# One queue for the early loads, all of W2 behind the first rows, and an early table load

## The chip, the cores and the metric

The kernel runs on all 8 cores of one Trainium2 chip, each core with its own eighth of the batch and no exchange between cores. The time is that of the slowest core on the device, in microseconds (us). A core has TensorE (matmuls), VectorE (DVE in rows), ScalarE (ACT), GpSimd (POOL) and SyncE (SP), which here only issues DMAs; all engines run their own instruction streams in order and wait for each other by semaphores.

## The reference

512 examples, 39 fields. Each field looks up a row of 16 floats in its own table, which gives `e` of (512, 39, 16). Two layers of a compressed interaction network follow, then a small MLP:

```python
def _cin_layer(x0, xk, W, b):
    out = jnp.einsum('bhd,bmd,shm->bsd', xk, x0, W) + b[None, :, None]
    return jax.nn.relu(out)
x1 = _cin_layer(x0, x0, W1, b1)      # W1 (128, 39, 39)
x2 = _cin_layer(x0, x1, W2, b2)      # W2 (128, 128, 39)
z = jnp.concatenate([x1.sum(axis=-1), x2.sum(axis=-1)], axis=-1)
h = jnp.concatenate([z, dense_ctx], axis=1)
h = jnp.maximum(h @ W_top1 + b_top1, 0.0)
h = jnp.maximum(h @ W_top2 + b_top2, 0.0)
y = h @ W_top3
```

All is float32. W2 is the largest input of a core, 2.5 MB.

## The kernel before, in words

A core owns 64 examples, cut into three parts of 16, 16 and 32 examples. Example and coordinate together make 1024 columns, 256 for each of the first two parts and 512 for the last.

Loading. SyncE asks for the ids (line 286), then for the first three of ten pieces of W2 (`EARLY = 3`, line 290), waits until the rows of part 0 have landed (semaphore `gathered[0]`), and asks for the other seven pieces and for b1 and b2 (lines 291, 292). ScalarE asks for `select`, the two halves of the first layer's weights `w1_fwd` and `w1_bwd`, and `fold` (lines 500 to 503). GpSimd waits for the ids, adds the table offsets (line 309) and issues the gathers (line 313): five for part 0, five for part 1 once part 0 is turned, ten for part 2 later, some of them between its other work.

Front of the work. VectorE clears `x_split` (line 352), casts `select` (354), adds the two halves of the weights (357), subtracts three pieces of W2 from their rounded copies (`w2_low_piece`, 361), then masks the gathered rows of part 0 (`set_apart(0)`, 370). TensorE turns these rows so that fields are on the partitions (`turn(0)`, 576), ScalarE and VectorE split the result into a rounded part and the rest (512, 378), TensorE repeats fields by a matmul with `select` (591), VectorE multiplies (`product`, 388) and TensorE sums with the weights (`layer1`, 601), seven steps of this for each part. `finish_x1` (394) adds b1 and clips; it waits for b1 and b2. Behind the last product but ahead of `finish_x1(0)` VectorE masks the rows of part 1, since `APART1_AT = 6`.

Rounded and rest. The second layer multiplies in three matmuls (lines 641, 642, 645) with rounded copies of x1 and W2 and their rests. So each of the ten pieces of W2 needs a cast by ScalarE (`w2_high_piece`, 507) and a subtraction by VectorE (`w2_low_piece`, 361). Three of each came before `set_apart(0)` and `x_high_part(0)`; ScalarE did its other seven after `first_factor(0)`, VectorE did its other seven one after each group of the second layer.

Second layer. 4 pairs of column tiles, 10 groups of four fields, 2 halves: 80 groups of three matmuls. Each result is scaled by x0 and added, by VectorE (420) or by ScalarE (537) and GpSimd (335). The first layer of parts 1 and 2 runs between these groups (`layer1_behind`). Then the MLP (654, 719, 727, 732) and the store (302).

TensorE's program waited for the first piece of W2 before `turn(0)`; `WARM` is zero, so `keep_warm` issues nothing.

Of the kernel before, what the change touches and what calls it, by code (L numbers as in the profile page):

```python
# [71 lines left out]
GROUPS = -(-M // MG)  # L72
# [15 lines left out]
SCALED_RING = 6    # L88
APART1_AT = 6  
EARLY = 3  # L90

H1, H2 = 512, 256
O1, O2 = H1 // P, H2 // P
# [19 lines left out]
def build(nc, args, out):  # L113
# [4 lines left out]
    with ExitStack() as ctx:  # L118
        def sb(name, shape, dt=F32):
            return ctx.enter_context(nc.sbuf_tensor(name, shape, dt))  # L120

        def sem(name):
            return ctx.enter_context(nc.semaphore(name))


        select_raw = sb("select_raw", [X_ROWS, REPS * L1_ROWS + MP])
        select_sb = sb("select_sb", [X_ROWS, REPS * L1_ROWS + MP], F32R)
        fold_sb = sb("fold_sb", [P, MASK[SIZES[-1]].stop])
# [39 lines left out]
        h1 = sb("h1", [P, O1, BC])  # L168
        h2 = sb("h2", [P, O2, BC])
        y_sb = sb("y_sb", [1, BC])  # L170

        banks = ctx.enter_context(nc.psum_tensor("banks", [P, 8, BANK], F32))
        x1_bank = banks[:, 0, :]
# [10 lines left out]
        fold_in = sem("fold_in")  # L184
# [5 lines left out]
        rows_ready = sem("rows_ready")  # L190
        gathered = [sem(f"gathered{c}") for c in range(CHUNKS)]
        apart_ready = sem("apart_ready")
        x_cleared = sem("x_cleared")
        select_ready = sem("select_ready")
        w1_ready = sem("w1_ready")
# [88 lines left out]
        @block.sync  # L284
        def _(sp):
            sp.dma_start(ids_sb[:], ids.rearrange("p (k n) -> p k n", k=2)).then_inc(ids_in, 16)
            for n in range(GROUPS):
                if n == EARLY:
                    sp.wait_ge(gathered[0], 16 * FH[0])
                sp.dma_start(w2_raw[:, pieces(n)], w2[:, pieces(n)]).then_inc(w2_in[n], 16)  # L290
            sp.dma_start(b1_sb[:], b1).then_inc(small_in, 16)
            sp.dma_start(b2_rep[:], bass.AP(b2.tensor, 0, [[0, P], [1, S]])).then_inc(small_in, 16)
            sp.wait_ge(gathered[LAST], 16 * FH[LAST])
            sp.dma_start(dense_sb[:], dense_t).then_inc(mlp_in, 16)
            sp.dma_start(wt1_z_sb[:], wt1_z.rearrange("(k p) n -> p k n", p=P)).then_inc(mlp_in, 16)
            sp.dma_start(wt1_d_sb[:], wt1_d).then_inc(mlp_in, 16)
            sp.dma_start(wt2_sb[:], wt2.rearrange("(k p) n -> p k n", p=P)).then_inc(mlp_in, 16)
            sp.dma_start(bt2_sb[:], bass.AP(bt2.tensor, 0, [[1, P], [P, O2]]), allow_slow_non_contiguous=True).then_inc(mlp_in, 16)
            sp.dma_start(wt3_sb[:], bass.AP(wt3.tensor, 0, [[1, P], [P, O2]]), allow_slow_non_contiguous=True).then_inc(mlp_in, 16)

            sp.wait_ge(y_ready, 1)
            sp.dma_start(out.rearrange("b o -> o b"), y_sb[:]).then_inc(y_out, 16)
            sp.wait_ge(y_out, 16)
# [45 lines left out]

        @block.vector  # L350
        def _(dve):
            nc.vector.memset(x_split[:].bitcast(F32), 0.0).then_inc(x_cleared, 1)
            dve.wait_ge(select_in, 16)
            nc.vector.tensor_copy(select_sb[:], select_raw[:]).then_inc(select_ready, 1)
# [4 lines left out]
            def w2_low_piece(n):  # L359
                dve.wait_ge(w2_high_ready, n + 1)  # L360
                nc.vector.tensor_tensor(w2_low[:, pieces(n)], w2_raw[:, pieces(n)], w2_high[:, pieces(n)].bitcast(F32),  # L361
                                        ALU.subtract).then_inc(w2_low_ready, 1)
# [18 lines left out]
            def product(c, j):  # L381
                n, rep = c * L1_TILES + j, c * REPS + 1 + j
                dve.wait_ge(first_ready, c + 1)
                dve.wait_ge(rep_made, rep + 1)
                factor = rep_bank_of(c, 1 + j)
                if n >= PROD_RING:
                    dve.wait_ge(prod_used, n - PROD_RING + 1)
                nc.vector.tensor_tensor(prod[:, n % PROD_RING, 0:WIDTH[c]], first[:, COLS[c]], factor, ALU.mult  # L388
                                        ).then_inc(prod_ready, 1)
# [66 lines left out]
                    if at == X1_AT[c] + 2:  # L456
                        pool_x1(c)

            for n in range(EARLY):
                w2_low_piece(n)  # L460
            set_apart(0)
            x_low_part(0)
            for j in range(L1_TILES):
                product(0, j)
                if j == APART1_AT:
                    set_apart(1)
            finish_x1(0)
# [29 lines left out]

        @block.scalar
        def _(act):
            act.dma_start(select_raw[:], select).then_inc(select_in, 16)  # L500
            act.dma_start(w1_fwd_sb[:], w1_fwd).then_inc(w1_in, 16)
            act.dma_start(w1_bwd_sb[:], w1_bwd).then_inc(w1_in, 16)
            act.dma_start(fold_sb[:], fold).then_inc(fold_in, 16)

            def w2_high_piece(n):
                act.wait_ge(w2_in[n], 16)
                nc.scalar.copy(w2_high[:, pieces(n)], w2_raw[:, pieces(n)]).then_inc(w2_high_ready, 1)  # L507
# [39 lines left out]
                    if at == X1_AT[c]:  # L547
                        x1_high_part(c)

            for n in range(EARLY):  # L550
                w2_high_piece(n)
            x_high_part(0)
            first_factor(0)
            for n in range(EARLY, GROUPS):
                w2_high_piece(n)
            copy_scalars(0)
            x1_high_part(0)
# [10 lines left out]
        def _(pe):  # L568
# [118 lines left out]
                for _ in range(count):  # L687
                    nc.tensor.matmul(spare_bank[:, 0:P], w2_raw[:, 0:P], w2_raw[:, 0:P], start=True, stop=True)

            pe.wait_ge(w2_in[0], 16)  # L690
            keep_warm(WARM[0])
            pe.wait_ge(fold_in, 16)
            turn(0)
# [121 lines left out]
```

## Time and profile before

| | |
|---|---|
| median of 3 runs | 124.83 us (124.72 to 124.96) |
| the profiled execution | 124.65 us |
| span of its slowest core (5) | 122.9 us |
| spans of the cores | 119.2 to 122.9 us |
| TensorE matmuls busy | 96.3 us (78%) |
| VectorE busy | 79.7 us (65%) |
| ScalarE busy | 56.8 us (46%) |
| GpSimd busy | 70.7 us (58%) |
| bytes moved by DMA | 5.26 MB |

The chain that ended last is put down to TensorE for 66% of the span, to VectorE for 18% and to DMA for 8%. Busy shares are averages over stages: TensorE does nothing in the first 15 us and is nearly always busy after. The page's picture of the span in 40 slices shows it:

```profile
PE   0000076999809997999999999879999999996793
DMA  1994199500000011290000000000000000000000
```

### The profile page before, as it was taken

The page shows a single profiled execution, that of the slowest core. Times are in us where ns is not written, and L with a number is a line of the kernel's source. Part 1 is how long each engine was busy: PE and PEld are TensorE (multiplying, and loading weights), DVE is VectorE, ACT ScalarE, POOL GpSimd, SP SyncE. Part 2 cuts the span into 40 slices and gives each one's busy share as a digit, 9 for nine tenths or more (in the row PEclk, how much of TensorE's full clock was granted, in tenths as well). Part 3 has the DMA queues.
Part 4 walks back from the last instruction along what each step waited for, and adds up shares of the span by engine and source line. Part 5 has one row for each costly group of instructions (what it writes and reads, how often), then busy time and mean ns, then how long its engine had stood idle before and what let it go on. Part 6 is the DMA issues. An engine that isn't in the chain of part 4 may idle for free.

```text
span 122.9 us, 1625 instructions; the slowest of 8 cores (119.2 to 122.9 us)
## 1 busy us (share of the span) xinstructions
PE 96.3 (78%) x470; PEld 76.0 (62%) x470; DVE 79.7 (65%) x219; ACT 56.8 (46%) x188; POOL 70.7 (58%) x65
## 2 busy tenths in 40 slices
PE   0000076999809997999999999879999999996793
PEld 0000075888507875798656777558888888885691
DVE  2100914365175989989897366399998799896201
ACT  0422216622643156336972734937776887730000
POOL 0078108617732879965484775693888979980000
PEclk9999999999996899999999999999999999998555
DMA  1994199500000011290000000000000000000000
GB/s 37 268 244 140 20 256 247 88 3 11 5 3 5 1 8 5 23 317 20 0 0 0 0 0 3 0 0 0 8 0 0 3 0 0 0 0 0 0 0 0
DMA packets 4423, 5.26 MB, mean 43 GB/s; under 512 B 1564, under 2 KB 2652, under 8 KB 4415
## 3 DMA queue, kind: packets, MB, share of 16 engines
q1 hardware_dynamic: 3254, 3.73, 11.5%
q10 hardware_dynamic: 521, 1.28, 3.5%
q0 software_dynamic: 640, 0.17, 2.1%
q8 instruction: 3, 0.05, 0.2%
q14 instruction: 5, 0.04, 0.1%
HBM read 5.17 MB, written 0.00 MB: 42 GB/s over the span
## 4 chain that ended last, share of the span: by engine, by line
PE 66%; DVE 18%; DMA 8%; issue 5%; ACT 1%; ACTq 1%; DVEq 0%
PE banks L645 14%; PE banks L641 13%; PE banks L642 12%; PE banks L601 11%; DMA w_bwd_sb<-in_w_bwd 8%; DVE acc L420 5%; PE banks L576 5%; PE banks L591 3%; PE banks L727 3%; DVE w_low L361 2%; DVE emb_apart L370 2%; DVE prod L388 2%; PE banks L654 2%; PE banks L719 2%; DVE x_low L399 1%
## 5 line engine op out<-in xcount | busy, mean ns | idle before, releaser
L335 POOL TENSOR_TENSOR part<-part,scaled 128x512 f32<-128x512 f32 (+1 forms) x34 | 44.1, 1298 | 20.2 <-ACT scaled L537 17.3
L537 ACT ACTIVATE scaled<-banks,x 128x128 f32<-128x128 f32 x133 | 37.1, 375 | 23.5 <-PE banks L645 22.6
L420 DVE SCALAR_TENSOR_TENSOR acc<-banks,x,acc 128x128 f32<-128x128 f32 x131 | 36.1, 341 | 3.9 <-PE banks L645 3.9
L641 PE MATMUL banks<-w_high,x_high 128*128 128x512 f32 (+1 forms) x80 | 32.7, 408 | 0.5 <-ACT x_high L524 0.5
L645 PE MATMUL banks<-w_high,x_low 128*128 128x512 f32 (+1 forms) x80 | 31.7, 396 | 0.8 <-DVE x_low L399 0.8
L642 PE MATMUL banks<-w_low,x_high 128*128 128x512 f32 (+1 forms) x80 | 31.5, 393 | 0.0
L313 POOL DMA_INDIRECT emb<-in_tables,rows_sb x20 | 19.7, 987 | 13.4 <-PE banks L576 5.6
L601 PE MATMUL banks<-prod,w_sb 117*128 117x256 f32 (+1 forms) x42 | 17.9, 518 | 4.6 <-DVE prod L388 4.4
L576 PE MATMUL banks<-fold_sb,emb_apart 128*40 128x16 f32 (+1 forms) x96 | 7.4, 229 | 15.7 <-DVE emb_apart L370 15.6
L641 PEld LDWEIGHTS banks<-w_high,x_high 128*128 128x128 f32 x80 | 15.3, 192 | 5.3 <-issue 1.2
L645 PEld LDWEIGHTS banks<-w_high,x_low 128*128 128x128 f32 x80 | 15.2, 190 | 4.5 <-DVE x_low L399 1.2
L576 PEld LDWEIGHTS banks<-fold_sb,emb_apart 128*40 128x40 f32 x96 | 7.0, 163 | 16.5 <-issue 15.9
L642 PEld LDWEIGHTS banks<-w_low,x_high 128*128 128x128 f32 x80 | 15.3, 192 | 3.0 <-issue 0.2
L388 DVE TENSOR_TENSOR prod<-first,banks 117x256 f32<-117x256 f32 (+1 forms) x21 | 10.4, 504 | 7.4 <-issue 4.2
L591 PE MATMUL banks<-x_split,select_sb 104*117 104x256 f32 (+1 forms) x24 | 13.3, 579 | 1.1 <-DVE x_split L378 1.1
L601 PEld LDWEIGHTS banks<-prod,w_sb 117*128 117x128 f32 x42 | 8.2, 221 | 8.1 <-issue 5.6
L537 ACT ACTIVATE part<-banks,x 128x128 f32<-128x128 f32 x32 | 9.0, 381 | 6.0 <-PE banks L645 6.0
L507 ACT CAST w_high<-w_raw 128x512 fp32r<-128x512 f32 (+1 forms) x10 | 5.5, 608 | 6.9 <-DMA w_raw<-in_w 6.9
L361 DVE TENSOR_TENSOR w_low<-w_raw,w_high 128x512 fp32r<-128x512 f32 (+1 forms) x10 | 7.5, 768 | 0.0
L591 PEld LDWEIGHTS banks<-x_split,select_sb 104*117 104x117 f32 x24 | 5.0, 224 | 3.6 <-issue 2.8
L420 DVE SCALAR_TENSOR_TENSOR acc<-banks,x,b_rep 128x128 f32<-128x128 f32 x8 | 2.8, 346 | 4.8 <-PE banks L645 4.7
L357 DVE TENSOR_TENSOR w_sb<-w_fwd_sb,w_bwd_sb 117x896 f32<-117x896 f32 x1 | 1.1, 1093 | 5.8 <-issue 5.8
(43 smaller groups left out, 65.1 us busy)
## 6 DMA issues: line engine op xcount, KB each, us to landing
w_raw<-in_w SPq DMA_DIRECT2D x9, 256.0 KB, 4.3
wt_z_sb<-in_wt_z SPq DMA_DIRECT2D x1, 512.0 KB
wt_sb<-in_wt SPq DMA_DIRECT2D x1, 512.0 KB
w_fwd_sb<-in_w_fwd ACTq DMA_DIRECT2D x1, 409.5 KB
w_bwd_sb<-in_w_bwd ACTq DMA_DIRECT2D x1, 409.5 KB
select_raw<-in_select ACTq DMA_DIRECT2D x1, 396.5 KB
emb<-in_tables,rows_sb POOLq DMA_INDIRECT x20
w_raw<-in_w SPq DMA_DIRECT2D x1, 192.0 KB
```

Of the source, the lines that this page charges most:

```text
L313: nc.gpsimd.indirect_dma_start(out=emb[:, n, :], out_offset=None, in_=tables, in_offset=bass.IndirectOffsetOnAxis(ap=rows_sb[:, n:n + 1], ...
L335: nc.gpsimd.tensor_tensor(part[:, t, 0:width], part[:, t, 0:width], scaled[:, (n - 1) % SCALED_RING, 0:width], ALU.add).then_inc(part_adde ...
L361: nc.vector.tensor_tensor(w2_low[:, pieces(n)], w2_raw[:, pieces(n)], w2_high[:, pieces(n)].bitcast(F32), ALU.subtract).then_inc(w2_low_re ...
L388: nc.vector.tensor_tensor(prod[:, n % PROD_RING, 0:WIDTH[c]], first[:, COLS[c]], factor, ALU.mult).then_inc(prod_ready, 1)
L420: nc.vector.scalar_tensor_tensor(acc[:, odd, t, :], src, scalar, b2_rep[:] if opens and k == 0 else acc[:, odd, t, :], ALU.mult, ALU.add). ...
L537: last = nc.scalar.mul(dst[:, k * S:(k + 1) * S], l2_dst(bank)[:, k * S:(k + 1) * S], x0[:, t, m:m + 1])
L576: last = nc.tensor.matmul(turned(c)[:, d * E[c]:(d + 1) * E[c]], emb_apart[:, c, :, d], fold_sb[:, FOLD[E[c]]], start=True, stop=True)
L591: nc.tensor.matmul(rep_bank_of(c, i), select_sb[:, i * L1_ROWS:(i + 1) * L1_ROWS], x_split[:, COLS[c]], start=True, stop=True).then_inc(re ...
L601: nc.tensor.matmul(x1_bank[:, 0:WIDTH[c]], w1_sb[:, j, :], prod[:, n % PROD_RING, 0:WIDTH[c]], start=(j == 0), stop=(j == L1_TILES - 1)).t ...
L641: nc.tensor.matmul(dst, x1_high[:, tile], w2_high[:, cols], start=True, stop=False)
L642: nc.tensor.matmul(dst, x1_high[:, tile], w2_low[:, cols], start=False, stop=False)
L645: nc.tensor.matmul(dst, x1_low[:, tile], w2_high[:, cols], start=False, stop=True).then_inc(l2_made, 1)
```

## The change

SyncE's program now asks for the ids, `select`, `fold` and both halves of W1, then waits for the rows of part 0, then asks for all ten pieces of W2 (`LOADS_EARLY = 0`). ScalarE's program issues no DMA; it begins with a copy of one zero element to a place nobody reads, so that its table is loaded ahead of it. VectorE sets that zero first. The three early pieces of `w2_high` move behind `first_factor(0)`, and the three of `w2_low` go behind products 3, 4 and 5 of part 0. TensorE no longer waits for the first piece of W2. `EARLY` is still 3 and still says which piece follows which group of the second layer.

```diff
+LOADS_EARLY = 0
+W2_LOW_AT = (3, 4, 5)
...
             sp.dma_start(ids_sb[:], ids.rearrange("p (k n) -> p k n", k=2)).then_inc(ids_in, 16)
+            sp.dma_start(select_raw[:], select).then_inc(select_in, 16)
+            sp.dma_start(fold_sb[:], fold).then_inc(fold_in, 16)
+            sp.dma_start(w1_fwd_sb[:], w1_fwd).then_inc(w1_in, 16)
+            sp.dma_start(w1_bwd_sb[:], w1_bwd).then_inc(w1_in, 16)
             for n in range(GROUPS):
-                if n == EARLY:
+                if n == LOADS_EARLY:
                     sp.wait_ge(gathered[0], 16 * FH[0])
                 sp.dma_start(w2_raw[:, pieces(n)], w2[:, pieces(n)]).then_inc(w2_in[n], 16)
...
         def _(dve):
+            nc.vector.memset(zero[:], 0.0).then_inc(zero_set, 1)
...
-            for n in range(EARLY):
-                w2_low_piece(n)
             set_apart(0)
             x_low_part(0)
             for j in range(L1_TILES):
                 product(0, j)
+                if j in W2_LOW_AT:
+                    w2_low_piece(W2_LOW_AT.index(j))
                 if j == APART1_AT:
                     set_apart(1)
...
         def _(act):
-            act.dma_start(select_raw[:], select).then_inc(select_in, 16)
-            act.dma_start(w1_fwd_sb[:], w1_fwd).then_inc(w1_in, 16)
-            act.dma_start(w1_bwd_sb[:], w1_bwd).then_inc(w1_in, 16)
-            act.dma_start(fold_sb[:], fold).then_inc(fold_in, 16)
...
-            for n in range(EARLY):
-                w2_high_piece(n)
+            act.wait_ge(zero_set, 1)
+            nc.scalar.copy(act_first[:], zero[:])
             x_high_part(0)
             first_factor(0)
-            for n in range(EARLY, GROUPS):
+            for n in range(GROUPS):
                 w2_high_piece(n)
...
-            pe.wait_ge(w2_in[0], 16)
             keep_warm(WARM[0])
```

## Rows read from the trace of the kernel before

**Rows 1.** Spans of the cores, with each core's mean granted clock.

```profile
core 0: 120.4 us, clock 0.954
...
core 2: 122.5 us, clock 0.941
...
core 5: 122.9 us, clock 0.945
...
core 7: 122.3 us, clock 0.949
```

**Rows 2.** Chain of waits of core 5, its start: start us, us, what.

```profile
1.73 9.32 DMA w_bwd_sb<-in_w_bwd
...
12.11 1.09 DVE w_sb L357
...
15.01 0.41 DVE emb_apart L370
15.56 2.41 PE banks L576 x32
```

**Rows 3.** SyncE's timeline, cores 7 and 5: start us, us, engine, line, what.

```profile
17.66 0.43 SPq L291 DMA_DIRECT2D b_sb<-in_b  x1
...
17.22 0.43 SPq L291 DMA_DIRECT2D b_sb<-in_b  x1
```

**Rows 4.** Timeline of GpSimd and VectorE, cores 5 (first four) and 7.

```profile
5.92 0.50 POOL L309 TENSOR_TENSOR rows_sb<-ids_sb 128x20 int32<-128x20 int32 x1 [5.47 <-DMA ids_sb<-in_ids]
...
11.69 0.94 POOL L313 DMA_INDIRECT emb<-in_tables,rows_sb  x1 [0.27 <-issue]
...
13.12 1.89 DVE L361 TENSOR_TENSOR w_low<-w_raw,w_high 128x512 fp32r<-128x512 f32 x3
...
23.07 0.94 POOL L313 DMA_INDIRECT emb<-in_tables,rows_sb  x1 [0.27 <-issue]
...
5.61 0.52 POOL L309 TENSOR_TENSOR rows_sb<-ids_sb 128x20 int32<-128x20 int32 x1 [5.16 <-DMA ids_sb<-in_ids]
...
11.40 1.66 POOL L313 DMA_INDIRECT emb<-in_tables,rows_sb  x1 [0.27 <-issue]
...
14.47 0.89 DVE L370 TENSOR_TENSOR emb_apart<-emb,fold_sb 128x320 f32<-128x320 f32 x2 [0.42 <-DMA emb<-in_tables,rows_sb]
```

**Rows 5.** Busy time by stretch, core 5; last three columns: granted clock, DMA share, GB/s.

```profile
0.00:5.92 5.92, 0.00 (x0) 0.00 (x0) 1.17 (x2) 1.28 (x1) 0.21 (x5) 1.00 0.57 147
...
15.00:16.00 1.00, 0.44 (x7) 0.47 (x8) 0.81 (x3) 0.00 (x0) 0.00 (x0) 1.00 0.83 205
...
20.00:22.00 2.00, 1.63 (x5) 1.28 (x5) 1.07 (x3) 2.00 (x5) 1.46 (x3) 1.00 0.98 262
...
20.00:25.00 5.00, 4.63 (x16) 3.77 (x16) 2.56 (x7) 3.47 (x7) 3.21 (x4) 1.00 0.66 132
```

**Rows 6.** The page's DMA queues: packets, MB, share; and SyncE's wait for the store.

```profile
q0 software_dynamic: 640, 0.17, 2.1%
...
SPq L118 <- DMA out_y<-y_sb: 0.9, 1, 0.9
```

**Rows 7.** Timeline of ScalarE and VectorE, core 5, before the second layer.

```profile
2.20 0.90 ACTq L503 DMA_DIRECT2D fold_sb<-in_fold  x1
...
19.84 3.63 ACT L507 CAST w_high<-w_raw 128x512 fp32r<-128x512 f32 x7
...
25.51 0.89 DVE L370 TENSOR_TENSOR emb_apart<-emb,fold_sb 128x320 f32<-128x320 f32 x2 [0.32 <-DMA emb<-in_tables,rows_sb]
...
26.32 0.48 DVE L394 TENSOR_SCALAR x<-banks,b_sb 128x256 f32<-128x256 f32 x1
```

**Rows 8.** Stretch 30 to 31 of core 2; longest waits of VectorE, cores 7 and 0.

```profile
30.00:31.00 1.00, 1.00 (x4) 0.72 (x3) 0.36 (x2) 0.00 (x0) 0.70 (x1) 0.50 0.09 8
...
DVE acc L420 <- PE banks L645: 8.5, 11, 3.3
...
DVE acc L420 <- PE banks L645: 4.5, 9, 0.9
```

More of the change, by code:

```diff
@@ L170, in build @@
         y_sb = sb("y_sb", [1, BC])
+        zero = sb("zero", [1, 1])
+        act_first = sb("act_first", [1, 1])
         banks = ctx.enter_context(nc.psum_tensor("banks", [P, 8, BANK], F32))
@@ L192, in build @@
         apart_ready = sem("apart_ready")
+        zero_set = sem("zero_set")
         x_cleared = sem("x_cleared")
```

## The prediction

> **What bounds the kernel now.** I read the spans of the cores first, because the time is that of the slowest one. Core 5 needs 122.9 us, core 2 122.5, core 7 122.3, and core 0 only 120.4 [rows 1]. The profiled execution took 124.65 us, so 1.75 us lie around core 5's span; the median of the three runs, 124.83, lies 0.18 above it. The sum below is made on the profiled execution.
>
> Second, the chain of waits, read from its start. On core 5 nothing of TensorE is on it before 15.56 us: until 11.05 the chain waits for the second half of the first layer's weights, then VectorE adds these halves, subtracts three pieces for `w2_low`, masks the gathered rows (`emb_apart`), and only then does TensorE turn them [rows 2]. The queries by engine say how much of this is VectorE's fault. On core 5 the rows had landed well before they were masked. SyncE is a clock for that: it issues seven pieces and then b1 after the same landing. On core 7 VectorE began the masking at 14.47 straight after a wait for the rows, so they landed at about 14.4, and b1 was issued at 17.66, 3.3 later; core 5 issued b1 at 17.22, so its rows had landed at 13.9 [rows 3, 4]. Core 5 therefore loses 1.0 us at this place to VectorE (masking at 14.93 to 15.01); core 7 loses nothing there, it stood idle 0.42 us for the rows [rows 4].
>
> What sets the landing of the rows is a chain of its own: the ids, asked for at 0.74, release GpSimd only at 5.92 (5.61 on core 7), then an addition of 0.50, then five gathers 1.21 apart [rows 4]. The ids are 20 KB. Up to 5.92 us the core moved 147 GB/s on average [rows 5], 0.87 million bytes: about as much as the ids with the whole of `select` and `w1_fwd` (396.5 and 409.5 KB in the page's list of issues), which come from ScalarE's queue. The ids share each DMA engine with these far larger packets.
>
> **The change part by part, and its sum.**
>
> *The ids alone at the head of one queue.* With every other early load behind them in the same queue, the ids have only their own packets before them. GpSimd's 640 packets of one row each took 2.1% of 16 engines' 122.9 us, 65 ns each [rows 6]; 128 packets of ids over 16 engines are 8 x 65 ns = 0.5 us from the start of the flow at about 2.0. I add 0.8 for the completion, so they land at 3.3. The bounds: the nearest small transfer is the output, whose wait is 0.9 us behind an issue of 0.27, so 0.74 + 1.2 + 0.5 = 2.4 at the earliest; at the latest 5.9, as before. I take 3.3, and the gathers start 2.6 us earlier on core 5 and 2.3 on core 7. The five gathers keep their duration, and from the ids to the last landing they keep core 5's 13.9 - 5.9 = 8.0 and core 7's 14.4 - 5.6 = 8.8: rows landed at 11.3 and 12.1.
>
> *The other loads in that queue.* SyncE issues four more DMAs; ScalarE's four ran from 0.74 to 2.20 + 0.90 [rows 7], 2.4 us, so SyncE is done at about 3.6; nothing else of SyncE is due before the rows land. The four and the ids are 1.27 MB (1.30 million bytes); at the 262 GB/s of a stretch in which SyncE's queue alone carried the W2 stream [rows 5] that is 5.0 us, so the last lands at about 7.5 instead of 11.05, and VectorE's addition of 1.09 ends near 8.7, before the rows at 11.3. Cost and gain: nothing, hidden behind the gathers; without that cover each us later would count in full. *The Trainium skill, "DMA: Bandwidth & Descriptors", section "Issuing engines are not separate DMA queues", says that DMAs of all issuing engines run on the same 16 DMA engines and that several issuers only save issue time. Read plainly it speaks against any gain in the landing of the loads as a whole; if it held for the ids as well, the sum would be that of the second rival below. No row of before shows one queue alone in this stretch.*
>
> *VectorE's three pieces leave the front.* They took 1.89 us [rows 4]. On core 5, 1.0 of that was in the way, on core 7 nothing. Masking so starts at 11.35 instead of 14.93 on core 5, 3.6 earlier, and at 12.15 instead of 14.47 on core 7, 2.3 earlier.
>
> *All of W2 behind the rows.* Before, three of ten pieces were there early. Now 2.56 million bytes, b2's 64 KB and the rows of the second part flow after the landing: 2.66 million bytes at 262 GB/s are 10.2 us. The flow started about 1.4 us after core 5's landing (205 GB/s in 15 to 16 [rows 5]), so it ends 11.6 after the landing: at 22.9 on core 5 and 23.7 on core 7, and b1 and b2 with it. `finish_x1(0)`, which waits for b1 and b2, stood at 26.32 on core 5 [rows 7], 11.4 after its masking began; carried along it would come at 22.7, and on core 7 (11.4 after 12.15) at 23.6. So the stream is late by 0.2 on the one and by 0.1 on the other. ScalarE's ten casts wait for the pieces; seven took 3.63 us back to back [rows 7], 0.52 each, against a piece each 1.0 us, so it ends half a us behind the last piece and holds `x1_high` by no more than 0.3.
>
> *The pieces of `w2_low` between products 3 to 5.* Three subtractions of 1.89 / 3 = 0.63 [rows 4] go between products. VectorE is not full there, 2.56 us busy from 20 to 25 [rows 5], so I charge half of one, 0.3 us for `finish_x1`; bounds nothing and the whole 1.89.
>
> *The second part's rows.* This is the term I am least sure of. The last gather of it was issued at 23.07 on core 5 and masking waited for it until 25.51 [rows 4, 7]. Carried along it lands at 21.9 (about 22.7 on core 7), now in the W2 stream, which ends at 22.9 (23.7), and beside the three subtractions. Bounds: no cost, if gathers aren't held; or they land with the end of the stream and 1.4 later, 2.4 in all. For the second effect one row is near: core 7's gather beside the weight addition and the first piece took 1.66 us instead of 0.94 [rows 4], 0.7 longer. I take 1.1 over the carried time on core 5, in which the costs of the two paragraphs before are hidden, since all of them hold the same `finish_x1`. Core 7's rows come later against its stream's end, which leaves less of the tail to them: 0.5 there, my choice between nothing and 1.1. *The Trainium skill, "SBUF — State Buffer", "Who interferes with whom", states that a VectorE instruction with two SBUF inputs contends with a GpSimd instruction that reads SBUF. A gather reads its offsets there; by that rule the products, which read PSUM, are harmless, and the three subtractions would each hold a gather. That is the third rival, with a result of its own.*
>
> *ScalarE's table load, the zero and the dropped wait of TensorE.* The load was the one ScalarE instruction before 5.92 us, 1.28 us long [rows 5], off the chain, and will sit in ScalarE's idle time before the first rows are turned; 1.28 us if that cover were gone. The one-element memset stands ahead of VectorE's clearing, behind which VectorE waits for `select` anyway. TensorE's wait for the first piece of W2 was over long before 15. Together nothing.
>
> *The sum.* Core 5: 122.9 - 3.6 + 1.1 = 120.4. Core 7: 122.3 - 2.3 + 0.5 = 120.5. Core 2, with 122.5, I take to gain like core 7 or a little more: 120.6. The slowest ends near 120.6, 2.3 us less: 124.65 - 2.3 = 122.35, and 122.5 beside the median. I name 122.6, since a delay on any one of eight cores lengthens the whole.
>
> **The rivals.** *A stretch of low clock moves (slower).* Core 2's granted clock was 0.50 from 30 to 32, 1.2 GHz, and its VectorE waited there. The same wait is 3.3 us on core 7, and on core 0 none longer than 0.9 [rows 8]. That is most of what parts the cores. TensorE's busy stretches now start 2.3 to 3.6 earlier on each core, beside thinner product work. If this makes the slowest core wait a second time for 3.3 us, its span is 120.6 + 3.3 + 0.5 = 124.4 and the time 126.2; the point from which it decides is a loss of 2.3 on one core. For it: nothing of the kernel aligns these stretches. Against: core 7 has its long wait already. *The opposite:* no core has a long wait; then the spans are those of core 0's kind, 120.4 - 1.9 = 118.5 to 119.2, and the time 121.0. *The one queue does not bring the ids sooner:* the rows land as before, core 5 gains its 1.0 and pays 0.5 to 1.1, core 7 pays 0.3: 122.6 as the slowest span, time 124.4, between no change and a little faster. Against it: the ids' 5 us for 20 KB. *The second part's rows come late:* three gathers held by 0.7 each and the stream's tail, 2.4 instead of 1.0: 124.0.
>
> **How the numbers follow.** The forecast case has 0.48; the late second part 0.14; ids not sooner 0.12; a long low-clock wait 0.13; none at all 0.13. The likeliest is 122.6. The range takes in the cases of 121.0, 124.0 and 124.4: 120.9 to 124.7, which leaves out the low-clock rival and little more. A difference under 0.2% (0.25 us) can't be told from none by this measurement. Faster: 0.48 + 0.14 + 0.13 and half of the ids' case, 0.81; same 0.06; slower 0.13.
>
> **What would show it.** Right: the addition of the ids near 3.3 to 3.6, masking near 11.3 to 12.2, TensorE's first matmul near 12 to 12.8, the weight addition over before 9, W2 flowing from about 13 to 23.5, `finish_x1(0)` near 24. Wrong: the ids still landing after 5; VectorE waiting over 1.5 us for the second part's rows, or `finish_x1` for b1 and b2; gathers of the second part lasting 1.6 instead of 0.94; a core whose VectorE waits over 3 us for matmuls near 28 to 32 and again later.

## The result, and the profile after

The changed kernel takes 123.11 us (median of 4 runs, 122.78 to 123.57) against 124.89 (124.72 to 125.39) of the kernel before, timed beside it. The ratio is 0.985, 95% interval [0.981, 0.990]: faster by 1.5%. The profiled execution took 123.13 us around a slowest span of 121.3, the same 1.8 us around it as before. Some executions of any kernel here are longer at a lower recorded clock on one half of the chip; the ratios leave them out. Two spans with their mean granted clock, to be read beside [rows 1]:

```profile
core 5: 118.4 us, clock 0.956
core 6: 121.3 us, clock 0.929
```

In this execution core 5, the slowest before, gained 4.5 us and is now the fastest. Core 6 had 121.1 us before and 121.3 now: it sets the end, though it gained nothing. Which core is slowest changes between executions of the changed kernel (6, 4, 5, and 2 beside 5 in its four runs). Over all eight the mean span went from 121.0 to 120.1. So the slowest span fell by 1.6 while the average core gained only 0.9, and two questions follow: what the front of the work gained, and who took part of it back.

The front, on core 5. The timeline (start us, us, engine, line, what, idle before it with its releaser) answers [rows 3, 4, 7]:

```profile
2.97 0.22 POOL L318 TENSOR_TENSOR rows_sb<-ids_sb 128x20 int32<-128x20 int32 x1 [2.52 <-DMA ids_sb<-in_ids]
...
9.79 1.09 DVE L367 TENSOR_TENSOR w_sb<-w_fwd_sb,w_bwd_sb 117x896 f32<-117x896 f32 x1 [2.66 <-DMA w_bwd_sb<-in_w_bwd]
11.07 5.14 SPq L299 DMA_DIRECT2D w_raw<-in_w  x10
11.15 0.89 DVE L380 TENSOR_TENSOR emb_apart<-emb,fold_sb 128x320 f32<-128x320 f32 x2 [0.28 <-DMA emb<-in_tables,rows_sb]
...
19.31 0.94 POOL L322 DMA_INDIRECT emb<-in_tables,rows_sb  x1 [0.27 <-issue]
...
23.81 0.90 DVE L380 TENSOR_TENSOR emb_apart<-emb,fold_sb 128x320 f32<-128x320 f32 x2 [1.90 <-DMA emb<-in_tables,rows_sb]
24.62 0.48 DVE L404 TENSOR_SCALAR x<-banks,b_sb 128x256 f32<-128x256 f32 x1
```

The ids release GpSimd at 2.97 instead of 5.92. SyncE, which waits for the rows of part 0, starts the W2 stream at 11.07, and the masking follows at 11.15, 3.8 us earlier than before. The rows of part 1 are the weak spot: the last gather is issued at 19.31 and VectorE still waits until 23.81, 4.50 us later, where before it was 2.44 (25.51 less 23.07). `finish_x1(0)` comes at 24.62 instead of 26.32. Averaged over the cores it moved from 26.29 to 24.58.

What comes behind it got longer. From `finish_x1(0)` to the end of the span a core needed 94.7 us on average before (93.7 to 96.6) and needs 95.5 after (93.8 to 96.3). So 1.7 were gained at the front and 0.8 given back. Core 6 shows where. Its stretches (us, then busy time and count of PE, PEld, DVE, ACT and POOL, granted clock, DMA share, GB/s) and the TensorE and the VectorE operation that waited:

```profile
24.88 2.42 PE L582 MATMUL banks<-fold_sb,emb_apart 128*40 128x16 f32 x32 [1.12 <-DVE emb_apart L380]
...
26.00:28.00 2.00, 2.00 (x21) 1.87 (x21) 0.63 (x2) 0.43 (x2) 1.70 (x2) 0.50 0.08 4
...
30.00:32.00 2.00, 2.00 (x8) 1.71 (x7) 0.72 (x2) 1.54 (x6) 1.53 (x2) 0.50 0.10 8
...
33.08 0.35 DVE L430 SCALAR_TENSOR_TENSOR acc<-banks,x,b_rep 128x128 f32<-128x128 f32 x1 [2.36 <-PE banks L651]
```

Core 0 of the kernel before, in the same stage:

```profile
28.00:30.00 2.00, 2.00 (x18) 1.75 (x17) 0.64 (x3) 0.37 (x1) 1.39 (x3) 1.00 0.05 4
```

The granted clock is 0.50, 1.2 GHz, from about 25.7 to 32.5, and VectorE waits 2.36 us for a result of the second layer. Before, only core 2 had such a stretch here [rows 8]. After, all eight cores have it: the clock falls between 25 and 27 and comes back between 29 and 32.5, and VectorE's wait is 1.1 to 2.7 us on all of them. The opposite happened on cores 5 and 7: they waited 3.2 and 3.3 us before and do not in this execution, which is why core 5 gained 2.8 us behind `finish_x1(0)` too.

Not all of this belongs to the change. A second profile of the same kernel (changed_again below) has the same means, 24.50 for `finish_x1(0)` and 95.7 behind it, but there cores 5 and 7 do wait 3.2 and 3.3 us, the stretch at 1.2 GHz is on seven cores and not on core 7, core 7 ends last with 121.4 us, and core 6 is the fastest with 118.7. So the gain at the front and the loss behind it are the change's; which core pays it isn't.

Last, the chain of waits of core 6 (start us, us, what), to be read beside [rows 2]:

```profile
2.52 8.19 DMA w_bwd_sb<-in_w_bwd
...
12.47 2.41 PE banks L582 x32
...
20.12 4.12 DMA emb<-in_tables,rows_sb
```

TensorE's first matmul moved to 12.47. The second half of W1 still stands at the head of the chain, as before, and the landing of part 1's rows (20.12 to 24.24) is a new link.

### The profile page after: what moved, and what is told of

Read it like the earlier page. It is cut to its first block, busy times and chain, and to the rows that moved or that the text cites. A ratio compares the mean times of both kernels' runs of the same rounds, so it can differ in the third digit from the quotient of the medians.

```text
span 121.3 us, 1627 instructions; the slowest of 8 cores (118.4 to 121.3 us)
## 1 busy us (share of the span) xinstructions
PE 98.4 (81%) x470; PEld 77.0 (63%) x470; DVE 81.3 (67%) x220; ACT 57.2 (47%) x189; POOL 69.9 (58%) x65
## 4 chain that ended last, share of the span: by engine, by line
PE 60%; DVE 17%; DMA 10%; issue 6%; POOL 3%; SPq 1%; ACT 1%; DVEq 0%
PE banks L647 13%; PE banks L651 12%; PE banks L648 12%; PE banks L607 8%; DMA w_bwd_sb<-in_w_bwd 7%; PE banks L582 5%; DVE acc L430 5%; DMA emb<-in_tables,rows_sb 3%; POOL emb L322 3%; PE banks L732 3%; DVE emb_apart L380 3%; DVE prod L398 2%; PE banks L597 2%; PE banks L660 2%; PE banks L724 2%
## 5 line engine op out<-in xcount | busy, mean ns | idle before, releaser
L543 ACT ACTIVATE scaled<-banks,x 128x128 f32<-128x128 f32 x133 | 37.2, 375 | 22.9 <-PE banks L651 22.1
L647 PE MATMUL banks<-w_high,x_high 128*128 128x512 f32 (+1 forms) x80 | 33.3, 416 | 0.5 <-ACT x_high L530 0.5
L607 PE MATMUL banks<-prod,w_sb 117*128 117x256 f32 (+1 forms) x42 | 18.4, 527 | 3.1 <-DVE prod L398 3.1
L651 PEld LDWEIGHTS banks<-w_high,x_low 128*128 128x128 f32 x80 | 15.5, 194 | 4.6 <-DVE x_low L409 1.2
L371 DVE TENSOR_TENSOR w_low<-w_raw,w_high 128x512 fp32r<-128x512 f32 (+1 forms) x10 | 9.2, 920 | 0.0
L518 ACT CAST x_split<-banks 40x256 fp32r<-40x256 f32 (+1 forms) x3 | 1.3, 436 | 14.1 <-PE banks L582 14.1
```

Source lines behind the costliest of these rows:

```text
L543: last = nc.scalar.mul(dst[:, k * S:(k + 1) * S], l2_dst(bank)[:, k * S:(k + 1) * S], x0[:, t, m:m + 1])
L607: nc.tensor.matmul(x1_bank[:, 0:WIDTH[c]], w1_sb[:, j, :], prod[:, n % PROD_RING, 0:WIDTH[c]], start=(j == 0), stop=(j == L1_TILES - 1)).t ...
L647: nc.tensor.matmul(dst, x1_high[:, tile], w2_high[:, cols], start=True, stop=False)
L651: nc.tensor.matmul(dst, x1_low[:, tile], w2_high[:, cols], start=False, stop=True).then_inc(l2_made, 1)
```

## The experiments

Twelve kernels were run. All diffs but the first are against the changed kernel. The ratio is to the kernel before, timed on the same chip. The changed kernel was timed again only beside low_out_of_products, rows1_after_mask and w2_second_half_held (as changed_again); the others are compared with it by their ratios.

### Halves of the change

**one_queue_only**: the kernel before with the four loads behind the ids in SyncE's queue, and nothing else.

```diff
+            sp.dma_start(select_raw[:], select).then_inc(select_in, 16)
+            sp.dma_start(fold_sb[:], fold).then_inc(fold_in, 16)
+            sp.dma_start(w1_fwd_sb[:], w1_fwd).then_inc(w1_in, 16)
+            sp.dma_start(w1_bwd_sb[:], w1_bwd).then_inc(w1_in, 16)
...
-            act.dma_start(select_raw[:], select).then_inc(select_in, 16)
-            act.dma_start(w1_fwd_sb[:], w1_fwd).then_inc(w1_in, 16)
-            act.dma_start(w1_bwd_sb[:], w1_bwd).then_inc(w1_in, 16)
-            act.dma_start(fold_sb[:], fold).then_inc(fold_in, 16)
```

> The kernel before with all early loads in SyncE's queue (ids, select, fold, both halves of W1), the three early pieces of W2 behind them, and nothing else changed. Theory A (the gain comes from the ids at the head of their queue, but it needs VectorE's pieces out of the way): the ids land near 3 us and the rows near 11.3, but VectorE's three subtractions now wait for pieces of W2 that land last, near 11 to 12.5, so masking starts at 13.3 to 14.3 instead of 14.0 to 15.1; time 123.9 to 124.7. Rival B (the ids alone bring the whole gain): masking near 11.5 to 12, time 122.9 to 123.3.

Measured: 125.69 us median, 124.61 the lowest of 4 runs, beside 125.33 of the kernel before (124.67 the lowest of 25). The four lie too far apart for a ratio (124.61 to 131.02), so this kernel is read by its timeline alone, here core 5's:

```profile
2.86 0.22 POOL L313 TENSOR_TENSOR rows_sb<-ids_sb 128x20 int32<-128x20 int32 x1 [2.41 <-DMA ids_sb<-in_ids]
...
12.62 2.08 DVE L365 TENSOR_TENSOR w_low<-w_raw,w_high 128x512 fp32r<-128x512 f32 x3
14.62 0.89 DVE L374 TENSOR_TENSOR emb_apart<-emb,fold_sb 128x320 f32<-128x320 f32 x2
```

The ids come at 2.86 by this edit alone. Yet the masking (13.40 to 15.02 over the cores, 13.88 to 15.12 before) hardly moves, as the W1 addition ends late and the three subtractions stand behind it.

**w2_behind_only**: the changed kernel with these four loads issued by ScalarE again.

```diff
-            sp.dma_start(select_raw[:], select).then_inc(select_in, 16)
-            sp.dma_start(fold_sb[:], fold).then_inc(fold_in, 16)
-            sp.dma_start(w1_fwd_sb[:], w1_fwd).then_inc(w1_in, 16)
-            sp.dma_start(w1_bwd_sb[:], w1_bwd).then_inc(w1_in, 16)
...
+            act.dma_start(select_raw[:], select).then_inc(select_in, 16)
+            act.dma_start(w1_fwd_sb[:], w1_fwd).then_inc(w1_in, 16)
+            act.dma_start(w1_bwd_sb[:], w1_bwd).then_inc(w1_in, 16)
+            act.dma_start(fold_sb[:], fold).then_inc(fold_in, 16)
```

> The changed kernel with the four loads issued by ScalarE as before, so only W2 and its pieces are moved. Theory A (two queues share the engines, so the ids are slow whether or not W2 is beside them): ids at 4.5 to 5.5 us, rows at 13 to 14, masking at 13.1 to 14.2, the rows of part 1 late by 1.5 to 2.5 us as in the changed kernel; time 124.3 to 125.3, no gain. Rival B (the three pieces of W2 in the way of the rows made the gain): ids near 3 to 3.5, masking near 11.5, time 122.9 to 123.4.

Measured: 125.53 us, ratio 1.000 [0.996, 1.003]. Core 5's timeline:

```profile
5.68 0.52 POOL L314 TENSOR_TENSOR rows_sb<-ids_sb 128x20 int32<-128x20 int32 x1 [5.23 <-DMA ids_sb<-in_ids]
...
14.02 0.89 DVE L376 TENSOR_TENSOR emb_apart<-emb,fold_sb 128x320 f32<-128x320 f32 x2 [3.83 <-DMA emb<-in_tables,rows_sb]
```

Now VectorE is free 3.83 us early and waits for rows that land as late as before. The two edits need each other: the ids alone leave VectorE in the way, the subtractions alone leave the rows late. This kernel also pays for the moved stream: part 1's rows now meet it, are masked 4.5 to 4.9 us behind their last issue, and `finish_x1(0)` comes at 27.3 to 28.0, on average 1.3 us later than before. No W2 traffic runs in the first 12 us of this kernel and the ids still take until 5.68, so it is the loads of the other queue that hold them.

### Where the rows of part 1 lose their time

**rows1_at_once**: GpSimd no longer waits until part 0 is turned.

```diff
-            pool.wait_ge(x_turned, 1)
```

> The changed kernel, with the five gathers of part 1 issued straight behind those of part 0 instead of after part 0 is turned. Theory A (after the change the late rows of part 1, landing 4.1 to 4.5 us behind their last issue inside the W2 stream, hold VectorE and TensorE by 1.8 to 2.5 us, and TensorE's clock falls in this wait): rows 1 land near 17, VectorE masks them straight behind product 6, TensorE has no wait before it turns part 1, and the low-clock stretch near 26 to 31 is shorter or gone; time 119.5 to 121.8. Rival B (W2's stream, b1 and b2 behind it, ends no earlier and is the real bound of finish_x1): finish_x1(0) stays at 24 to 24.5 with a wait for DMA b1 or b2, and the time at 122.3 to 123.2. Rival C (the low clock is not caused by this wait): finish_x1 comes at 23 but the same stretch of low clock follows; 121.5 to 122.5.

Measured: 125.02 us, ratio 0.998 [0.995, 1.001]: the gain of the change is gone. The spans fall apart:

```profile
core 1: 123.1 us, clock 0.951
...
core 7: 117.2 us, clock 0.953
```

The first cast of ScalarE, on core 1 and then on core 7:

```profile
17.90 0.36 ACT L517 CAST x_split<-banks 40x256 fp32r<-40x256 f32 x1 [15.68 <-remote]
...
14.51 0.37 ACT L517 CAST x_split<-banks 40x256 fp32r<-40x256 f32 x1 [12.29 <-PE banks L581]
```

On core 1 ScalarE's first cast starts at 17.90, though TensorE's 32 turning matmuls start at 12.63 and run 2.39 us, so 2.9 us pass with nothing of this core's records to fill them; the releaser is told as "remote". Core 3 loses 2.8 us in the same way (cast at 17.77), cores 0 and 2 lose 2.3 and 2.0, and cores 4 to 7 nothing. The mean span over its ten runs, 119.84, is the better for the earlier rows (120.25 over the four of the changed kernel), and the slowest core is the worse. Why the cast is held stays open.

**w2_second_half_held**: pieces 5 to 9 of W2, b1 and b2 are asked for only when the rows of part 1 have landed. It was run once.

```diff
             for n in range(GROUPS):
...
+                if n == 5:
+                    sp.wait_ge(gathered[1], 16 * FH[1])
```

> The changed kernel, with pieces 5 to 9 of W2, b1 and b2 asked for only once the rows of part 1 have landed. Theory E (the W2 stream holds the rows of part 1): they land 2.2 to 2.6 us behind the issue of their last gather, as part 0's do, near 21.5, instead of 4.1 to 4.5; ScalarE and finish_x1(0) then wait for the held pieces and for b1 and b2 until about 27 to 28, so the time is 125 to 127. Rival F (the subtractions of VectorE hold them): still 4 us or more behind the last issue.

Measured: 127.19 us. Core 5's timeline:

```profile
19.47 0.94 POOL L324 DMA_INDIRECT emb<-in_tables,rows_sb  x1 [0.27 <-issue]
...
21.98 0.89 DVE L382 TENSOR_TENSOR emb_apart<-emb,fold_sb 128x320 f32<-128x320 f32 x2
...
29.10 0.48 DVE L406 TENSOR_SCALAR x<-banks,b_sb 128x256 f32<-128x256 f32 x1 [6.23 <-DMA b_rep<-in_b]
```

and a stretch of it:

```profile
20.00:22.00 2.00, 2.00 (x7) 1.64 (x6) 1.91 (x5) 0.00 (x0) 0.41 (x1) 1.00 0.07 5
```

beside the same stretch of core 5 of the changed kernel:

```profile
20.00:22.00 2.00, 2.00 (x7) 1.66 (x6) 1.82 (x4) 1.41 (x3) 0.25 (x1) 1.00 1.01 285
```

With the DMA engines at a share of 0.07 the last gather, issued at the same time, has landed by 21.98, at most 2.5 us after its issue; with them at 1.01 it takes 4.5. The W2 stream is the cause. Over the eight cores it is 2.4 to 2.5 us here against 4.1 to 4.7 in the changed kernel. The time of the whole is lost elsewhere: b1 and b2, at the end of the held stream, keep `finish_x1(0)` waiting for 6.23 us.

How the stream holds the rows is seen in the packets. The gathers run in queue q0, the W2 stream in q1. Core 5 of the changed kernel, packets, MB and share from 14.5 to 19.5, in which all five gathers of part 1 are issued, and then from 19.5 to 23:

```profile
q1 hardware_dynamic: 687, 1.26, 96.2%
...
q1 hardware_dynamic: 723, 0.78, 78.5%
q0 software_dynamic: 160, 0.04, 9.4%
```

In the first 5 us not one packet of the gathers is recorded, though the first gather was issued at 14.46; all 160 move in the next 3.5 us, the last of them with the last of the stream, between 22.5 and 23. With the stream held, the first packets of part 1 are recorded from 16.5 on and those of the last gather at 21 to 22.

**low_out_of_products**: the three subtractions go behind the products and `set_apart(1)`.

```diff
-                if j in W2_LOW_AT:
-                    w2_low_piece(W2_LOW_AT.index(j))
...
+            for n in range(EARLY):
+                w2_low_piece(n)
```

> The changed kernel, with the three w2_low subtractions behind x1_low_part(0) instead of between products 3 to 5. Theory E (the W2 stream on the shared DMA engines holds the rows of part 1): masking of part 1 stays at 23.4 to 24.3, and the time rises by 0.5 to 1.5 us, since the subtractions of 0.68 each now stand ahead of the second layer. Rival F (the subtractions hold the gathers): masking of part 1 at 21.5 to 22.5, and the time falls or stays.

Measured: 122.83 us, ratio 0.978 [0.972, 0.983]. Core 5's timeline:

```profile
19.31 0.94 POOL L322 DMA_INDIRECT emb<-in_tables,rows_sb  x1 [0.27 <-issue]
...
24.06 0.89 DVE L380 TENSOR_TENSOR emb_apart<-emb,fold_sb 128x320 f32<-128x320 f32 x2 [2.17 <-DMA emb<-in_tables,rows_sb]
```

Without the subtractions between the products the rows land no sooner and the gathers last 0.94 as before. They cost nothing that the times show, neither where the change put them nor where this kernel put them; the 0.5 to 1.5 us that I expected did not appear.

**changed_again**, the changed kernel once more on the chip of this group, gives the measure: 123.09 us, ratio 0.982 [0.977, 0.986]. VectorE's longest waits on its cores 5 and 7 are those that the first profile of the changed kernel did not have:

```profile
32.68 0.35 DVE L430 SCALAR_TENSOR_TENSOR acc<-banks,x,b_rep 128x128 f32<-128x128 f32 x1 [3.18 <-PE banks L651]
...
32.51 0.35 DVE L430 SCALAR_TENSOR_TENSOR acc<-banks,x,b_rep 128x128 f32<-128x128 f32 x1 [3.25 <-PE banks L651]
```

> The changed kernel once more, on the chip of the three others of this group, so that they are compared with it on one chip. Expected 0.983 to 0.988 of the kernel before; ids at 2.5 to 3.1 us, masking of part 1 at 23.4 to 24.3, clock 1.2 GHz from about 26 to 30 on most cores.

**rows1_after_mask**: GpSimd starts part 1's gathers when part 0 is masked, about 2 us sooner.

```diff
-            pool.wait_ge(x_turned, 1)
+            pool.wait_ge(apart_ready, APART)
```

> The changed kernel, with the gathers of part 1 released when part 0 is masked (the semaphore apart_ready) instead of when it is turned, about 2.1 us earlier. Theory A (the late rows of part 1 hold the front): masking of part 1 near 21.6 to 22.8, and a time 1 to 2 us under the changed kernel. Rival D (gathers in flight beside TensorE's first turning hold ScalarE, as seen on cores 0, 1 and 3 when they went out at once: ScalarE began its cast of part 0 2.3 to 2.9 us after TensorE's last turning matmul): the same hold on those cores, first cast of x_split at 16 to 18 us there, and a time of 124.5 or more.

Measured: 123.03 us, ratio 0.984 [0.979, 0.990]. The last gather is issued 1.5 to 2.3 us sooner than in changed_again, but the masking of part 1, at 22.9 to 23.6 against 23.5 to 23.9, comes only 0.4 sooner on average. Core 5's gather queue from 15.5 to 19.5 and then from 19.5 to 22.5, and its masking:

```profile
q0 software_dynamic: 64, 0.02, 5.1%
...
q0 software_dynamic: 96, 0.02, 5.4%
...
23.06 0.89 DVE L380 TENSOR_TENSOR emb_apart<-emb,fold_sb 128x320 f32<-128x320 f32 x2 [0.31 <-DMA emb<-in_tables,rows_sb]
```

The five gathers went out from 12.10 to 16.96, and their packets still trickle until 22 to 22.5, where the stream ends. On the six cores that wait for the rows, these are masked 5.9 to 6.1 us behind the last issue, where it was 4.3 to 4.6 in changed_again. So the stream adds no fixed delay to a gather: the rows come in near the stream's end, almost whenever they were asked for.

The mean span over its runs is 119.0, 1.4 below changed_again's, and still the time is the same, since one core sets it:

```profile
core 1: 117.3 us, clock 0.967
...
core 7: 121.1 us, clock 0.943
```

Core 7's stretches:

```profile
30.00:32.00 2.00, 1.48 (x7) 0.87 (x5) 0.00 (x0) 0.98 (x4) 1.06 (x2) 1.00 0.05 4
...
36.00:38.00 2.00, 2.00 (x6) 1.60 (x5) 0.65 (x3) 1.14 (x4) 0.17 (x1) 0.50 0.02 4
```

and its timeline:

```profile
32.52 0.35 DVE L430 SCALAR_TENSOR_TENSOR acc<-banks,x,b_rep 128x128 f32<-128x128 f32 x1 [3.22 <-PE banks L651]
```

This is the long wait that cores 5 and 7 had before the change and in changed_again: 3.22 us at a granted clock of 1.00, with the low clock only after it.

### The low clock

**warm_in_wait**: six matmuls that nobody reads fill TensorE's wait ahead of `turn(1)`.

```diff
+                    pe.wait_ge(w2_in[0], 16)
+                    keep_warm(6)
```

> The changed kernel with six matmuls of 128 x 128 into the spare bank, read by nobody, put before TensorE turns part 1, where it stands waiting 1.1 to 2 us for the masked rows. Theory A (TensorE's clock falls to 1.2 GHz from 25.5 because of this wait, and it costs 1 to 2 us behind it): granted clock stays 1.00 on most cores from 25 to 31, VectorE's wait for the first matmuls of the second layer shrinks from 1.1 to 2.7 us to under 1; time 121.3 to 122.4. Rival C (the clock falls for the thin turning matmuls and the cast chain, not for the wait): the stretch stays, and the time is 123.0 to 123.4.

Measured: 123.89 us, ratio 0.988 [0.984, 0.993], not better than the changed kernel. Cores 5 and 0, one stretch each:

```profile
28.00:30.00 2.00, 2.00 (x12) 1.69 (x11) 1.90 (x6) 0.93 (x4) 1.46 (x3) 1.00 0.06 5
...
28.00:30.00 2.00, 2.00 (x6) 1.61 (x5) 1.21 (x5) 0.00 (x0) 1.39 (x3) 0.50 0.06 4
```

Counting matmuls shows what the clock is worth: 12 in two microseconds on core 5, 6 on core 0. The six matmuls fill the wait only in part. On cores 1, 5 and 6 TensorE now comes to `turn(1)` with no recorded wait, and these three don't have the stretch; the other five still wait 0.3 to 1.0 us and have it, from 27 to 28 on. Core 1 has the long wait of 3.2 us in its place, and the low clock from 36. So neither expectation was met: where the wait was filled the stretch went, but not on all cores, and the slowest core gained nothing.

### The other waits of the front

**w1_behind_mask**: VectorE adds the halves of W1 behind the masking and splitting of part 0.

```diff
-            dve.wait_ge(w1_in, 32)
-            nc.vector.tensor_tensor(w1_sb[:], w1_fwd_sb[:], w1_bwd_sb[:], ALU.add).then_inc(w1_ready, 1)
...
             x_low_part(0)
+            dve.wait_ge(w1_in, 32)
+            nc.vector.tensor_tensor(w1_sb[:], w1_fwd_sb[:], w1_bwd_sb[:], ALU.add).then_inc(w1_ready, 1)
```

> The changed kernel, with VectorE's addition of the two halves of W1 moved behind the masking of part 0, into its 2.6 us of idle time while TensorE turns. Theory G (in the changed kernel the loads behind the ids land at 9.2 to 10.7 us instead of the 7.5 I forecast, so the addition of 1.09 and not the rows holds the masking on most cores): masking of part 0 starts 0.3 to 1.0 us earlier on those cores, straight behind a wait for the rows, at 10.3 to 11.0; everything behind shifts with it, time 0.3 to 0.8 us under the changed kernel, 0.976 to 0.981 of before. Rival H (the rows land at the same moment anyway): masking and time as in the changed kernel.

Measured: 123.06 us, ratio 0.985 [0.981, 0.988]. Core 5's timeline:

```profile
11.77 0.90 DVE L377 TENSOR_TENSOR emb_apart<-emb,fold_sb 128x320 f32<-128x320 f32 x2 [4.16 <-DMA emb<-in_tables,rows_sb]
```

VectorE now stands idle 3.5 to 5.4 us for the rows, and the masking comes at 10.8 to 11.8 as in the changed kernel (10.6 to 11.8). So the late W1, at the head of core 6's chain, is not what bounds the masking over the cores; the rows are, and the 0.3 to 0.8 us that I expected did not come.

**three_moves** is w1_behind_mask and rows1_after_mask together; **four_moves** adds the subtractions behind `x1_low_part(0)`.

> The changed kernel with the addition of W1 behind the masking and the gathers of part 1 released by the masking. Theory A and G together: masking of part 0 at 10.3 to 11.0, of part 1 at 22 to 23, finish_x1(0) near 23.3, and fewer cores with the stretch at 1.2 GHz; time 121.5 to 122.8, 0.970 to 0.981 of before. Rival I (one core in eight still gets a wait of VectorE of 3.2 us for TensorE near 29 to 32, whatever stands ahead of it): median spans of the cores near 118, but the slowest at 120.5 to 121, and the time no better than 122.8.

> As three_moves, and the three w2_low subtractions behind x1_low_part(0). Theory: since TensorE's last product matmul and not VectorE sets finish_x1(0) once the rows of part 1 are early, taking 2.0 us of VectorE work from between the products brings finish_x1(0) 0 to 0.5 us earlier, and the three subtractions then cost up to 1 us ahead of the second layer; time within 0.6 us of three_moves. If it is slower by over 0.8 us, the subtractions between the products were the right place.

Measured: 123.45 us, ratio 0.987 [0.983, 0.992], and 122.88, ratio 0.981 [0.977, 0.984]. In three_moves a cost appears that neither part has alone, and part 1 is masked at 23.1 to 24.5, no sooner than in the changed kernel. Core 5's timeline:

```profile
12.16 1.08 DVE L468 TENSOR_TENSOR w_sb<-w_fwd_sb,w_bwd_sb 117x896 f32<-117x896 f32 x1
12.52 1.55 POOL L322 DMA_INDIRECT emb<-in_tables,rows_sb  x1 [3.36 <-DVE emb_apart L377]
```

The gather that begins while VectorE adds two SBUF tiles takes 1.55 instead of 0.94, on all eight cores.

**no_first_copy**: ScalarE's first instruction is the cast it needs, without the copy ahead.

```diff
-            act.wait_ge(zero_set, 1)
-            nc.scalar.copy(act_first[:], zero[:])
```

> The changed kernel without ScalarE's copy of the zero, so that its table load stands where the first real instruction puts it. Theory (ScalarE does nothing before 14 us, and a table load of 1.28 us starts at once when its program begins, since it stands ahead of the first wait): table load at 0.7 us all the same, time as in the changed kernel, 0.982 to 0.986 of before. Rival J (the load comes only behind the wait for the turned rows): table load at about 14, ScalarE's first cast 1.28 us later, and a time 1.0 to 1.3 us above the changed kernel.

Measured: 123.45 us, ratio 0.986 [0.981, 0.990]. Core 0's timeline:

```profile
14.35 1.28 ACT L518 ACT_TABLE_LOAD   x1 [14.35 <-PE banks L580]
...
23.68 0.90 DVE L380 TENSOR_TENSOR emb_apart<-emb,fold_sb 128x320 f32<-128x320 f32 x2 [0.54 <-DMA emb<-in_tables,rows_sb]
```

The table load does stand on the path: it begins when the first rows are turned, and holds the first cast and all products behind it by its 1.28 us. Yet the masking of part 1 is as early as with the copy, because its wait for rows shrinks to 0.54 to 1.31 us. The landing of part 1's rows sets the pace, and whatever comes before it has 1 to 2 us to spare. The low clock between 27 and 31.5 is recorded on two cores only, 2 and 6; cores 5 and 7 have it at 35 to 38, behind waits of 3.3 us. This kernel so prices both: from `finish_x1(0)` to the end cores 0, 1, 3 and 4, with neither, need 92.4 to 93.7 us, cores 2 and 6, with the early low clock, 95.5 and 95.4, and cores 5 and 7, with the long wait, 97.1 and 97.0.

## Why the prediction came out as it did

The direction held and 123.11 lies in the range; it is 0.5 above the 122.6 named. Several steps missed, partly against each other, and that the sum came so near is in part luck.

- *The ids at the head of one queue.* Forecast 3.3 us; measured 2.44 to 3.05. Two terms in it were weak: the 640 packets carry 0.17 MB [rows 6], so each held four rows of 64 bytes and not one, and no row gives the 0.8 charged for the completion. What parts this kernel from w2_behind_only, 2.97 against 5.68 on core 5, is only the queue of the four large loads. The Trainium skill, "DMA: Bandwidth & Descriptors", section "Queues, rings and completion order", says that each DMA engine takes turns between its queues packet by packet. By that rule a small transfer beside a large one in another queue shares each engine with it, and one ahead of it in the same queue doesn't; as to the ids the trace agrees, 5.68 against 2.97. It doesn't as to part 1's gathers: on core 5 none of their packets moved beside 687 of the stream's, so taking turns packet by packet is not all that happens here. The rule of the Trainium skill's section "Issuing engines are not separate DMA queues", weighed in the prediction, did not decide the ids: the rival built on it, rows landing as before, fell.
- *The other loads.* Forecast: the last lands at 7.5. Measured: the W1 addition starts at 9.22 to 10.72. This step was wrong in size, since I took the rate of the later W2 stream for the whole. From 2 to 6 us the cores moved only 135 to 180 GB/s on average, as core 6 shows:

```profile
2.00:3.00 1.00, 0.00 (x0) 0.00 (x0) 0.00 (x0) 0.21 (x2) 0.19 (x1) 1.00 0.82 67
3.00:4.00 1.00, 0.00 (x0) 0.00 (x0) 0.00 (x0) 0.00 (x0) 0.72 (x2) 1.00 0.64 94
...
6.00:7.00 1.00, 0.00 (x0) 0.00 (x0) 0.00 (x0) 0.00 (x0) 0.90 (x1) 1.00 0.89 294
```

  Whether the queue, the small loads at its head or the gathers beside it made the slow start, no run separates. And 1.24 of the 1.30 million bytes had moved by 9.0 us on core 6, while the addition started at 10.72: the tail is the other part. The lateness was hidden as forecast, with at most 0.3 us left over on cores like 6, where the addition ends after the rows have landed.
- *The subtractions leave the front.* Masking forecast at 11.35 and 12.15 on cores 5 and 7, measured at 11.15 and 11.20. Core 5's part was right; core 7's rows came 1 us sooner, since the 8.8 us carried over for it held the gather of 1.66 us [rows 4], and no gather of part 0 there takes over 1.13 now.
- *W2 behind the rows, and the subtractions between products.* The stream ended about as forecast, between 22.5 and 23 on core 5 (forecast 22.9), and `finish_x1(0)` never waits for b1 or b2. The 0.3 us charged for the subtractions was nothing (low_out_of_products). The third rival, three gathers held by 0.7 each, fell as to its cause: all gathers of part 1 lasted 0.94, because each subtraction began when a gather already ran. The hold itself exists (three_moves, 1.55 us).
- *The second part's rows.* This term was mis-sized. I took 1.1 us over the carried time on core 5 and 0.5 on core 7; the landing at 23.8 instead of about 21.7 makes it 2.1, near the upper bound of 2.4. That bound had the mechanism, rows landing with the end of the stream and a tail behind it (w2_second_half_held, rows1_after_mask). The 2.44 that I carried over came from a last gather issued at 23.07 [rows 4], when the old stream had ended. `finish_x1(0)` came at 24.62 and 24.66 on these cores, against 23.8 and 24.1.
- *The table load.* Counted as nothing and nothing it was. The cover is not ScalarE's idle time alone: even on the path its 1.28 us vanish in the wait for part 1's rows (no_first_copy).
- *The rest unchanged.* The sum carried each core's time behind `finish_x1(0)` over as it was. This step failed: the low clock came on all eight (seven in changed_again), and the rest was 0.8 us longer on average (1.0 there). Six cores lost 0.8 to 2.2 us; cores 5 and 7 were 2.8 and 0.7 shorter without their long waits, but in changed_again, with them, 1.4 shorter and 1.0 longer. That is the mechanism of the low-clock rival, in another form than I priced: no core lost 3.3 us a second time. For core 5 the sum said 120.4 and it took 118.4; the core that ended last, 6, wasn't in my sum at all.

So the forecast came out near because it was too hopeful on the front by 0.6 to 0.8 us, and, in the execution that was profiled, too gloomy on the rest of the two cores I followed. The second part is luck: with their long waits, as in changed_again, core 7 ends at 121.4.

What stays open. Why the clock falls at 25 to 27 on all cores of the changed kernel: TensorE stands idle there 0.2 to 2.2 us before `turn(1)`, against 0.3 or less before the change; w1_behind_mask, with 0.8 to 2.1, has it on all eight cores as well, no_first_copy, with 1.1 or less, on two, and warm_in_wait only on the five cores where a wait was left. That speaks for the wait as a cause. But it does not decide core by core: the two cores of no_first_copy are ones on which no wait is recorded there, and in changed_again core 7 waited 1.21 us and didn't lose it before 34, and in rows1_after_mask core 1 waited 1.31 us and kept its clock while core 2 waited 0.28 and lost it. And open is the other hold, 3.2 us of VectorE at a recorded clock of 1.00, which is mostly on cores 5 and 7, comes and goes between two executions of one kernel, and set the slowest core of rows1_after_mask and of changed_again. No version here is shown to beat the changed kernel: low_out_of_products (0.978) and four_moves (0.981) overlap with it (0.982 and 0.985).

## What to carry to other kernels

A small load on which a chain depends goes ahead of the large ones in one and the same queue; but its gain shows only once the work that waits behind it on the engine is out of the way too, so the two are priced and made together. When a stream is moved later, ask which small transfers it will then meet: here the next part's rows came 4.1 to 4.7 us behind their last issue instead of at most 2.7, which took back more than every other step of the front together. Asking for them 2 us sooner brought 0.4, as they came in with the end of the stream; only a pause in the stream brought them at once. On eight cores sum every core's chain, and not only the chain of the one that is slowest now.

## What the runs showed that I had not expected

- The rows of the last gather came at most 2.5 us behind its issue with the stream held, 4.1 to 4.7 beside a stream of 280 GB/s, and about 6 when they were asked for 2 us sooner: they waited for the stream's end.
- On core 6 the early loads moved at 67 and 94 GB/s from 2 to 4 us and at 294 from 6 to 7, though the DMA engines were 0.64 to 0.89 busy all the while.
- A gather begun beside a VectorE addition of two SBUF tiles took 1.55 us, one begun before such an operation 0.94.
- All eight cores (seven in the second profile) ran at 1.2 GHz for 3 to 7 us with TensorE recorded as fully busy, with a wait of no more than 2.2 us just ahead.
